# Joined local attention: three turns and copies of a tile put in another order on TensorE and ScalarE

## The diff under test

Two places move in TensorE's step, and one in ScalarE's. The turn of the attention output of tile n - 1 goes ahead of the value projection of tile n + 3. The turn of the shift of tile n + 1 goes ahead of the output products of tile n - 1, and in the step i = 5 also ahead of the turn of the shifted rows. ScalarE copies the turned output before it squares q and k and copies v, which were in front of it. The list of takers follows. VectorE, GpSimd and the DMA queue keep their order, and no instruction is added or removed.

```diff
@@ takers
                 if i + 1 < TL:
                     takers += [("max0", n + 1), ("max1", n + 1)]
+                if 0 < i < TL - 1:
+                    takers += [("o", n - 1)]
                 if i + 3 < TL:
                     takers += [("v", n + 3)]
-                if 0 < i < TL - 1:
-                    takers += [("o", n - 1)]
+                if i + 1 < TL:
+                    takers += [("shift", n + 1)]
                 if i:
                     takers += [("y", n - 1)]
                 if i == LAST_FIRST + 2:
                     takers += [("fh", a)]
-                if i + 1 < TL:
-                    takers += [("shift", n + 1)]
@@ scalar, tile_steps
                     if i + 3 < TL:
                         copy_qk(n + 3)
-                        square_and_v(n + 3)
                     if i == LAST_FIRST + 2:
                         turned_rows(PAIR * (here // TL))
                     if i:
                         turned_output(n - 1)
+                    if i + 3 < TL:
+                        square_and_v(n + 3)
                     if i + 1 < TL:
                         turned_shift(n + 1)
@@ tensor, tile_steps
                     values(n)
                     if i + 1 < TL:
                         maxima(n + 1)
+                    if 0 < i < TL - 1:
+                        turn_output(n - 1)
                     if i + 3 < TL:
                         project(n + 3, "v")
                     if i + 1 < TL:
                         scores(n + 1)
-                    if 0 < i < TL - 1:
-                        turn_output(n - 1)
+                        turn_shift(n + 1)
                     if i:
                         output(n - 1)
                     if i == LAST_FIRST + 2:
                         turn_shifted(a)
-                    if i + 1 < TL:
-                        turn_shift(n + 1)
```

## The program it belongs to

```python
def _layer(x, wqkv, qs, ksc, wo, lg, lb, w1, b1, w2, b2):
    h = shift_token(x)
    q, k, v = jnp.split(h @ wqkv, 3, axis=-1)        # to heads
    q, k = rotary_xpos(l2norm(q) * qs, l2norm(k) * ksc)
    o = local_attention(q, k, v)                     # softmax over own and previous window
    x = x + o @ wo
    h = shift_token(x)
    h = (h - mu) / jnp.sqrt(var + 1e-05) * lg + lb
    a, g = jnp.split(h @ w1 + b1, 2, axis=-1)
    return x + (a * gelu(g)) @ w2 + b2
```

## Where the time went without the edit

| | before |
|---|---|
| median of 3 runs | 3558.08 us |
| the profiled execution | 3565.64 us, span 3563.9 us |
| PE, DVE, ACT, POOL busy | 81%, 66%, 44%, 22% of the span |
| mean granted TensorE clock | 0.896 |
| PE idle before the output products, until `l_oT` is copied | 28.0 us in 36 waits, and 9.3 us in 12 waits in the last call |
| PE idle before the subtraction, until `l_shiftT` is copied | 17.2 us in 48 waits, and 5.7 us in 16 waits in the last call |

### Profiler output for the unedited kernel

How to read it: one execution, slowest core, us unless ns; L and a number is a source line. 1 busy time by engine, 2 the same in 40 slices (tenths; PEclk the granted TensorE clock), 3 DMA queues, 4 the chain that set the end, 5 groups by cost and what they waited for, 6 DMA issues and landing times. The chain is left out here.

```text
span 3563.9 us, 89421 instructions
## 1 busy us (share of the span) xinstructions
PE 2876.6 (81%) x35760; PEld 1960.6 (55%) x35760; DVE 2357.3 (66%) x6687; ACT 1563.8 (44%) x3160; POOL 768.8 (22%) x815
## 2 busy tenths in 40 slices
PE   3768888689876888769986787967998688798996
PEld 2635555556554556556654455645755355575654
DVE  6576764676777666466677676756577777656457
ACT  4145535344434544534342554452534355354432
POOL 4122312221113221321111322131111133112111
PEclk8679999699987999869998899977999799999998
DMA  1011100000002100000000210000010111000000
GB/s 43 1 45 27 24 8 2 1 3 24 14 1 56 36 12 9 2 1 3 28 10 1 59 34 16 3 2 2 4 32 6 41 30 28 5 4 3 24 14 7
DMA packets 64208, 59.20 MB, mean 17 GB/s; under 512 B 16371, under 2 KB 53156, under 8 KB 63782
## 3 DMA queue, kind: packets, MB, share of 16 engines
q1 hardware_dynamic: 62550, 52.72, 5.5%
q10 hardware_dynamic: 1232, 0.61, 0.1%
HBM read 35.76 MB, written 2.10 MB: 11 GB/s over the span
## 5 line engine op out<-in xcount | busy, mean ns | idle before, releaser
L1377 POOL TENSOR_TENSOR l_ss<-l_ss,neghalf 128x16 f32<-128x16 f32 x48 | 182.5, 3802 | 328.0 <-DVE l_ss L1428 328.0
L2438 ACT ACTIVATE l2r_P<-l2r_bank_score 128x512 f32<-128x512 f32 x240 | 130.2, 595 | 134.0 <-PE l2r_bank_score L2160 134.0
L2438 ACT ACTIVATE l2a_P<-l2a_bank_score 128x512 f32<-128x512 f32 x240 | 130.2, 595 | 130.2 <-PE l2a_bank_score L2160 130.2
L256 ACT ACT_TABLE_LOAD x64 | 82.1, 1283 | 219.4 <-PEq L2908 38.1
L191 POOL TENSOR_TENSOR ln_y_rstd<-ln_var_eps,neghalf 128x4 f32<-128x4 f32 x52 | 52.6, 1012 | 500.2 <-DVE ln_var_eps L212 464.0
L1754 PE MATMUL l_ring<-l1f_qkv,x_normT 128*128 128x512 f32 x288 | 154.4, 655 | 3.0 <-DVE l_hid L1491 1.3
L2330 DVE CUSTOM_DVE_ANT_0 l2r_masked<-l2r_bank_ring,l2r_neg_wide 128x512 bf16<-128x512 f32 (+1 forms) x192 | 111.5, 621 | 57.6 <-PE l2r_bank_ring L2129 57.3
L2330 DVE CUSTOM_DVE_ANT_0 l2a_masked<-l2a_bank_ring,l2a_neg_wide 128x512 bf16<-128x512 f32 (+1 forms) x192 | 111.7, 621 | 54.8 <-PE l2a_bank_ring L2129 53.8
L2129 PE MATMUL l2r_bank_ring<-l2r_k_head,l2r_q_head 32*128 32x128 f32 x1824 | 130.8, 284 | 14.9 <-DVE l2r_m L2330 7.4
L2160 PE MATMUL l2a_bank_score<-l2a_q_head,l2a_k_head 32*128 32x128 f32 x1920 | 140.6, 284 | 1.8 <-DMA l2a_q_head<-l2a_shiftT 0.7
L2129 PE MATMUL l2a_bank_ring<-l2a_k_head,l2a_q_head 32*128 32x128 f32 x1824 | 132.0, 285 | 12.4 <-DVE l2a_m L2330 5.3
(11 more groups left out here) (1193 smaller groups left out, 8296.3 us busy)
## 6 DMA issues: line engine op xcount, KB each, us to landing
l_v_low<-l_v SPq DMA_DIRECT2D x84, 130.0 KB, 2.3
l2x_w<-in_L_ffn_w SPq DMA_DIRECT2D x72, 128.0 KB, 2.2
l1f_qkv<-in_L_ffn_wqkv SPq DMA_DIRECT2D x6, 768.0 KB, 5.3
l_v_low_last<-l_v_last SPq DMA_DIRECT2D x28, 130.0 KB, 2.3
l1f_tables<-in_l_tables SPq DMA_DIRECT2D x6, 512.0 KB, 4.0
l2e_w_last<-in_L_ffn_w SPq DMA_DIRECT2D x24, 128.0 KB, 2.3
x_in<-in_L_attn_hidden_states SPq DMA_DIRECT2D x8, 256.0 KB, 3.0
out<-x_res SPq DMA_DIRECT2D x8, 256.0 KB, 2.6
```

Of the source, the lines that this page charges most:

```text
L256: act.activation(b.warm[:, column:column + 1], b.neghalf[:, 0:1], func)
L1377: pool.tensor_tensor(ss[:, n % 2], ss[:, n % 2], b.neghalf[:, 0:2 * H8], ALU.pow).then_inc(s["rn_ready"], 1)
L2438: act.activation(self.P[:, use % self.P_RING].rearrange("k h q -> k (h q)"), self.score_bank(h, g)[:, :], ACT.Exp, scale=self.scale).then_ ...
```

## Expected

The prediction took TensorE to bound the steady tiles, with waits on ScalarE's copies to hide. Its sum, 4 x 1.2 + 0.3 = 5.1 us a pass, times 8 passes, saved 41 us, giving 3517 us, range 3504 to 3538.

## On the chip

The edit saved 1.4% of the run time.

The kernel after takes 3513.16 us (median of 4 runs, 3508.68 to 3515.85) against 3558.27 us before, measured beside it (4 runs, 3551.01 to 3563.76). The ratio is 0.986, with a 95% interval of 0.9828 to 0.9891, which is a gain of 39 to 61 us; the two medians by themselves lie 45 us apart (0.987). It is faster, by about 1.3%. The profiled execution before took 3565.64 us, more than all four, and the one after 3508.68, the least of its four (spans 3563.9 and 3507.0), so their difference, 56.9 us, is more than that of the medians.

The account below looks back on a forecast made before the run.

Parts of the forecast that it names:

- That TensorE bounds the tile: Steady tiles: TensorE sets the pace, busy 9.78 of 10.92 us at the full granted clock, while VectorE has 8.82.
- the waits are round trips through ScalarE: Steady tiles: TensorE's remaining time is mostly waiting for ScalarE's copies, 0.78 us before output products and 0.36 before the subtraction.
- 1.1 to 1.3 us a steady tile, 1.2 in the sum: Tiles i = 1 to 4 each save 1.1 to 1.3 us, for a period near 9.7; counted as 4 x 1.2 a pass.
- VectorE still fits: Steady tiles: VectorE's addition ends about 0.5 us later against the subtraction, but VectorE fills only about 9.2 us.
- The rival: VectorE's later addition and the shift wait put TensorE behind VectorE, losing 0.5 us in 48 steps: 3582 us; slower, chance 0.02.
- Steps 5 and 6 (of 0 to 7) gain 0.3 us a pass: Last steps of each pass: about 0.5 us lost in step 5, about 0.8 saved in step 6, together +0.3.
- the output products queue behind the shift turn in step 5: Step 5: output products and turn of shifted rows queue behind the wait for the late shift, costing about 0.5 us.
- step 6 gets 0.8 back: Step 6: TensorE waits for y_norm anyway, but saves about 0.8 us behind that wait.
- The total: Whole kernel: 5.1 us a pass, times 8 passes, saves 41 us, for 3517 us; faster by over 0.3%, chance 0.94.

## Review

### Why the prediction was right, and which terms were mis-sized

**The main cause.** In every steady tile of the local attention (steps 1 to 4 of each of its 8 passes), TensorE, which sets the pace, stood still twice for a copy by ScalarE: 0.78 us between turning the attention output and its products, and 0.36 us between turning the shift and the subtraction. The change puts other work of TensorE between each turn and what needs its copy. A steady tile went from 10.92 to 9.47 us, with TensorE busy in all of it, and 32 such steps give 46 us; the medians lie 45 us apart (3558.27 to 3513.16; the interval of the ratio, 0.9828 to 0.9891, is 39 to 61 us). The output turn alone gave a tile of 9.90 us and 3522.96 us in all, the shift turn alone 10.34 and 3546.99, against 3561.54 for the kernel before, measured beside them. With the change but ScalarE's old order, the tile stayed at 9.47 and the time was 3512.28 us: TensorE's order makes the gain.

**That TensorE bounds the tile, and that the waits are round trips through ScalarE: right.** Each move alone removed its own wait, or all but a part of it, and left the other: with the output turn moved alone the 0.36 us wait stayed, with the shift turn moved alone one of 0.62 us stayed before the products. The Trainium skill, "TensorE: Matmul & The Clock Gate", Step-by-step: what each phase is for, says that matmuls themselves stay in program order, and only weight loads are pulled ahead; the traces agree: the shift turn stood behind the 0.78 us wait of the products, and with its place alone changed it ran ahead of them, while TensorE waited for their copy.

**1.1 to 1.3 us a steady tile, 1.2 in the sum: too small, it is 1.44.** This is a term that was mis-sized, by 0.24 us in 32 steps, 7.7 us in all. The estimate stayed near the idle time that the profile shows, 0.78 + 0.36 = 1.14. Read from start to start, the stretch from output turn to the next work of TensorE fell from 1.44 to 0.49 us (0.95 won), the value projection behind it from 0.96 to 0.87 (0.09), and the stretch from shift turn to the next work from 0.58 to 0.16 (0.42), while the output products took 1.09 instead of 1.06: 1.43 in all. So here the waits cost more than their idle figures. The turn of the output lasts 0.66 us in its row, and with other work behind it that work starts 0.49 us after the turn's start: next to a wait this overlap of 0.17 us is lost too, and counts as busy time. In all, 9.78 busy us of before did the work that now takes 9.47. Why the value projection takes 0.09 us less was not traced further.

**VectorE still fits: right.** The forecast was that its addition comes about 0.5 us later against the subtraction, and that it has room for that. The addition started 0.47 us ahead of the subtraction before and 0.10 behind it after, 0.57 later. VectorE has 8.83 us of work in a tile of 9.48, and still idles 0.37 us before its addition. The rival, in which it becomes the pace in every tile and the time is 3582 us, did not happen; TensorE waits for the shift in step 5 alone.

**Steps 5 and 6 (of 0 to 7) gain 0.3 us a pass: a gain of 0.58 in the two passes at full clock, a loss in the six others.** The reasoning was that the output products queue behind the shift turn in step 5 (0.5 us lost) and that step 6 gets 0.8 back. The later addition makes the shift of step 5 later too: it was ready 7.88 us behind the subtraction, instead of 7.29. Where the granted clock was 1.00 the signs came out so: step 5 took 9.70 instead of 9.12 (0.58 lost) and step 6 took 8.18 instead of 9.34 (1.16 back). What the step left out was the clock. In the other six passes it was 0.85 to 0.92 over step 5, and in three of them also 0.72 or 0.73 over step 6, behind TensorE's new wait of 1.87 us, and the two steps took 19.12 to 19.69 instead of 18.46. The sum has 2.4 us won here over the 8 passes; in the trace 4.6 are lost. With the shift turn of step 5 put back behind the products, that wait was 0.34 us, step 5 was 8.60 us and at clock 1.00 in all passes. But the low clock then came in step 6 of four passes, behind a wait of 1.96 us for the normalised rows, and the time, 3511.44 us, was not told apart.

**The total: near, and in part by luck.** In the two traces, 46.1 us are won in the steady steps at full clock, and 8.4 because five steady steps of the trace before had the lower clock and none did after; 4.6 us are lost in steps 5 and 6. That is 49.9 us of 56.9. Of the other 7, 1.5 are one more stretch at the lower clock, in the trace before, right behind step 6 of the seventh pass; the rest lies outside the passes and was not traced further. The stretches at the lower clock cost nearly the same in both traces: 8.4 and 1.5 us before, and 9.3 after, which is what the passes took in steps 5 and 6 beyond 17.88 us each. The forecast time, 3517 us, was 4 us above the median. Its two mis-sized terms hide each other: the steady tiles gave 7.7 us more than the sum has, and steps 5 and 6 gave 7.0 less, while the 8.4 us of the low clock before stand in no term of it. And an interval of 39 to 61 us does not tell the 41 us of the sum from the 48 that it would give with the right tile.

### What to carry to other kernels

When the engine that sets the pace makes something that another must copy before it can go on, put independent work of its own between the two, and size the gain from start to start of its instructions, not from the idle figure alone (here 1.44 us against 1.14). Then look at the irregular steps, at the edges of a loop, where less filler is left: the same order there put 1.76 us of work (1.16 of products and 0.60 of turned rows) behind a result of VectorE that was late. Before moving a third engine's order along, check whether its copy has slack; here it had 0.49 us, and its order did not matter.

### What the hardware showed that was not expected

The granted TensorE clock fell for short stretches in the middle of dense work, and each time cost 1.2 to 1.8 us. In such a stretch it was 0.50, the lower of the two levels (1.2 of 2.4 GHz), and eight output products took 1.98 us instead of 1.16. Before, with two gaps in each steady tile, this came in 5 of the 32 steady steps, and once behind step 6. In the four kernels of the experiments, which hide one or both gaps, and in the changed kernel, it came in none of 160 steady steps. It came in steps 5 and 6, within 1.5 us of the end of the longest wait of TensorE there (1.76 to 1.96 us), in 4 to 6 of 8 passes. The other passes had the same wait and no such fall. So there were about as many falls in the passes of each kernel, 4 to 6, and what the change moved is where they came. The Trainium skill, "TensorE: Matmul & The Clock Gate", A second HAM failure mode: psum-queue depth-cycling, tells of a kernel whose short idle times between groups of matmuls make the clock go up and down. The trace before agrees in that the clock did so in tiles with no wait but those of 0.78 and 0.36 us; that these waits were the reason is not shown, since hiding them did not end the falls. Which passes are hit differs between traces: the changed kernel has none in its third and fourth pass, and with ScalarE's old order, and the same order on TensorE, it is the fifth and sixth. What decides it was not settled: a run that fills those last waits with other work of TensorE was not tried.
